# Expert weights in four buffers loaded two experts ahead, with their high halves written by ScalarE

**Profile.** How to read it: one execution, slowest core, us unless ns; L and a number is a source line. 1 busy time by engine, 2 the same in 40 slices (tenths; PEclk the granted TensorE clock), 3 DMA queues, 4 the chain that set the end, 5 groups by cost and what they waited for, 6 DMA issues and landing times.

```text
span 1506.2 us, 22069 instructions
## 1 busy us (share of the span) xinstructions
PE 1406.3 (93%) x6710; PEld 1124.5 (75%) x6710; DVE 1254.7 (83%) x1900; ACT 1035.6 (69%) x1688; POOL 605.3 (40%) x501
## 2 busy tenths in 40 slices
PE   5899999878899999998699999999999999999998
PEld 4788888666688888887477777777777777777776
DVE  5688888576588888886899899898999998998988
ACT  5677777554477677775677777777777777777776
POOL 0333333234333433333044455444555444555443
PEclk9899999889699999998799999999999999999999
DMA  6000000000000000000123322223322223323222
GB/s 247 15 2 0 0 0 0 1 17 0 0 1 1 0 0 0 0 0 1 43 105 110 129 109 105 105 105 117 126 105 105 105 105 122 122 105 105 105 106 97
DMA packets 21676, 94.76 MB, mean 63 GB/s; under 512 B 2960, under 2 KB 3472, under 8 KB 13200
## 3 DMA queue, kind: packets, MB, share of 16 engines
q1 hardware_dynamic: 21648, 94.42, 17.3%
HBM read 92.83 MB, written 1.57 MB: 63 GB/s over the span
## 4 chain that ended last, share of the span: by engine, by line
PE 65%; POOL 12%; DMA 12%; DVE 7%; issue 2%; ACT 1%; POOLq 0%; SPq 0%; DVEq 0%; ACTq 0%
PE banks L173 15%; PE banks L174 14%; PE banks L175 14%; DMA arena_f<-in_ew 11%; POOL arena_f32r L324 6%; PE banks L1032 6%; POOL arena_f32r L321 5%; PE banks L1055 4%; PE banks L1057 3%; PE banks L1051 3%; DVE arena_f L785 3%; PE banks L952 1%; PE banks L959 1%; PE banks L967 1%; DVE arena_f L858 1%
## 5 line engine op out<-in xcount | busy, mean ns | idle before, releaser
L890 DVE TENSOR_TENSOR arena_f<-arena_f 128x1024 f32<-128x1024 f32 x256 | 339.3, 1326 | 60.5 <-ACT arena_f L544 56.7
L544 ACT ACTIVATE arena_f<-banks,arena_f 128x1024 f32<-128x1024 f32 x252 | 282.7, 1122 | 128.4 <-PE banks L175 128.3
L886 DVE TENSOR_TENSOR arena_f32r<-arena_f,arena_f32r 128x1024 fp32r<-128x1024 f32 x256 | 349.8, 1366 | 16.2 <-ACT arena_f32r L529 7.2
L173 PE MATMUL banks<-arena_f32r 128*128 128x512 f32 (+3 forms) x860 | 343.2, 399 | 6.5 <-DVE arena_f32r L886 2.7
L321 POOL TENSOR_TENSOR arena_f32r<-arena_f,constants 128x256 fp32r<-128x256 f32 x128 | 177.4, 1386 | 397.7 <-DMA arena_f<-in_ew 397.7
L174 PE MATMUL banks<-arena_f32r 128*128 128x512 f32 (+3 forms) x860 | 330.0, 384 | 0.0
L175 PE MATMUL banks<-arena_f32r 128*128 128x512 f32 (+3 forms) x860 | 326.9, 380 | 0.0
L529 ACT ACTIVATE arena_f32r<-arena_f 128x1024 fp32r<-128x1024 f32 x256 | 271.6, 1061 | 71.1 <-PE banks L175 69.6
L279 POOL TENSOR_TENSOR arena_f<-arena_f,small 128x512 f32<-128x512 f32 (+2 forms) x192 | 175.3, 935 | 329.2 <-DVE small L704 329.1
L173 PE MATMUL banks<-normed_hi,arena_f32r 128*128 128x512 f32 (+1 forms) x598 | 248.3, 415 | 47.2 <-POOL arena_f32r L324 30.1
L175 PE MATMUL banks<-normed_hi,arena_f32r 128*128 128x512 f32 (+1 forms) x598 | 239.8, 401 | 0.0
(11 more groups left out here) (178 smaller groups left out, 1725.5 us busy)
## 6 DMA issues: line engine op xcount, KB each, us to landing
arena_f<-comb SPq DMA_DIRECT2D x63, 1024.0 KB, 4.8
arena_f<-in_ew SPq DMA_DIRECT2D x64, 257.0 KB, 2.7
arena_f<-in_ffn SPq DMA_DIRECT2D x1, 4630.5 KB, 21.7
arena_f<-in_a SPq DMA_DIRECT2D x1, 2048.0 KB, 10.8
arena_f<-in_tok SPq DMA_DIRECT2D x1, 1024.0 KB, 4.7
arena_f<-in_a SPq DMA_DIRECT2D x1, 1024.0 KB, 7.6
out<-residual SPq DMA_DIRECT2D x2, 512.0 KB, 2.7
comb<-arena_f SPq DMA_DIRECT2D x1, 512.0 KB, 4.2
```

What stands on the lines that cost most here:

```text
L173: pe.matmul(o, w_hi, x_hi, start=start, stop=False, **kw)
L544: g = A(HG[k % 4], bank(4 + 2 * (k % 2), 2), ACT.Gelu, bias=WRAW[i][:, 512 + k // 2:513 + k // 2])
L886: V.tensor_tensor(HLO[k % 2], HG[k % 4], HHI[k % 2].bitcast(F32), ALU.subtract).then_inc(s["hl"], 1)
L890: V.tensor_tensor(HG[k % 4], HG[k % 4], CB[i][:, 1024 * (k % 2):1024 * (k % 2) + 1024], ALU.mult)\
```

**Timings so far.**

| | before |
|---|---|
| time, median of 3 | 1504.65 us |
| profiled execution, span | 1506.2 us |
| TensorE (PE) busy | 1406.3 us, 93% |
| VectorE (DVE) busy | 1254.7 us, 83% |
| ScalarE (ACT) busy | 1035.6 us, 69% |
| GpSimd (POOL) busy | 605.3 us, 40% |
| stretch 760 to 1506 us: PE, DVE, ACT, POOL busy | 710.54, 670.65, 543.70, 362.38 us |
| granted TensorE clock in that stretch | 1.00 |

**Reference program.**

```python
E, H, K = (64, 256, 42)
logits = x @ router_w + router_b
probs = jax.nn.softmax(logits, axis=-1)
top_w, top_idx = jax.lax.top_k(probs, K)
top_w = jax.nn.softmax(top_w, axis=-1)
...
comb = jnp.zeros((N, E), x.dtype).at[jnp.arange(N)[:, None], top_idx].set(top_w)
h = jax.nn.gelu(jnp.einsum('td,edh->teh', xt, w1) + b1, approximate=False)
y = jnp.einsum('teh,ehd->ted', h, w2) + b2
out = jnp.einsum('ted,te->td', y, comb)
```

**Change tried.** There are four weight buffers in place of two, raw and split, and the loops on SyncE, GpSimd, ScalarE and TensorE run over four experts; VectorE's loop stays at two. SyncE requests the weights of expert e + 2 once the fall of step 4e - 5 is done, and then the shares of expert e. ScalarE writes the high part of all 512 weight columns in one copy, for expert e + 2 after the third step of expert e, and for the first four experts ahead of the first GELU. GpSimd writes the low parts alone.

```diff
--- before.py
+++ after.py
@@ -25,6 +25,7 @@
 VC = 6
 LN_EPS = 1e-5
 LAG = 3
+NW = 4
 PW = 256
 P0 = 4 * F0 // 2 + 5
 
@@ -118,7 +119,7 @@
         G = SM[:, 32:64].rearrange("p (b e) -> p b e", b=B)
         LNG, LNB = SM[:, 64:65], SM[:, 65:66]
 
-        WRAW = [fa(6144 + 514 * i, 514) for i in range(2)]
+        WRAW = [fa(6144 + 514 * i, 514) for i in range(NW)]
         HG = [fa(2048 + 1024 * i, 1024) for i in range(4)]
         CB = [fa(10240 + 2048 * i, 2048) for i in range(2)]
         CT = FA[0:E, 14336:14336 + T]
@@ -131,8 +132,8 @@
         EB2 = FA[0:E, 9348:9348 + 128]
         HHI = [ra(1024 * i, 1024) for i in range(2)]
         HLO = [ra(2048 + 1024 * i, 1024) for i in range(2)]
-        WHI = [ra(4096 + 1024 * i, 512) for i in range(2)]
-        WLO = [ra(4608 + 1024 * i, 512) for i in range(2)]
+        WHI = [ra(4096 + 1024 * i, 512) for i in range(NW)]
+        WLO = [ra(4608 + 1024 * i, 512) for i in range(NW)]
         V8 = [SM[:, 184 + 8 * j:192 + 8 * j] for j in range(4)]
         RS16 = SM[:, 80:96]
         MX16 = SM[:, 96:112]
@@ -162,9 +163,9 @@
             rden p_pool zero_banks xtb_hi xtb_lo q_mm q_hi q_lo s_mm nmax exp p_done pt_mm pt_hi pt_lo av o_hi o_lo y_mm y_add
             gate_w gate_mm gate_sum gate_bc gate_g gates diag mod_pe mod w_hi w_lo h1_mm h1_act h1_lo y0_mm res0 ln_gain offset
             ffn_out logit_mm router dist inv_sum shares pair comb comb_t comb_s comb_bc comb_b comb_out
-            wsplit1 wsplit2 h_mm gelu scaled hh hl down final out_done""".split()
+            w_round wsplit1 wsplit2 h_mm gelu scaled hh hl down final out_done""".split()
         s = {k: sem(k) for k in names}
-        wld = [sem(f"ld_expert{i}") for i in range(2)]
+        wld = [sem(f"ld_expert{i}") for i in range(NW)]
         cbd = [sem(f"ld_comb{i}") for i in range(2)]
         block = ctx.enter_context(nc.Block())
 
@@ -234,6 +235,9 @@
                     .then_inc(cbd[i], 16)
             weights(0, 0)
             weights(1, 1)
+            sp.wait_ge(s["res0"], B)
+            weights(2, 2)
+            weights(3, 3)
 
             sp.wait_ge(s["comb_s"], 4)
             sp.dma_start(comb_dram, CT).then_inc(s["comb_out"], 16)
@@ -241,17 +245,19 @@
 
             shares(1, 1)
 
-            def expert(e, i):
-
-
-                sp.wait_ge(s["down"], 4 * e - 5)
-                weights(e, i)
-                sp.wait_ge(s["scaled"], 4 * (e - 1))
-                shares(e, i)
-
-            with sp.Fori(1, E // 2) as pair:
-                expert(2 * pair, 0)
-                expert(2 * pair + 1, 1)
+            def ahead(e, j):
+
+                sp.wait_ge(s["down"], 4 * e - 4)
+                weights(e + 2, j)
+                sp.wait_ge(s["scaled"], 4 * e - 4)
+                shares(e, j % 2)
+
+            with sp.Fori(0, E // 4 - 1) as four:
+                for j in range(4):
+                    ahead(4 * four + 2 + j, j)
+            for e in (E - 2, E - 1):
+                sp.wait_ge(s["scaled"], 4 * e - 4)
+                shares(e, e % 2)
             for half in range(2):
                 sp.wait_ge(s["final"], 2 * half + 2)
                 sp.dma_start(out[:, T // 2 * half:T // 2 * (half + 1)], HT[:, T // 2 * half:T // 2 * (half + 1)])\
@@ -317,24 +323,18 @@
             def split_weights(e, i, w):
 
                 c = slice(256 * w, 256 * w + 256)
-
-                nc.gpsimd.tensor_tensor(WHI[i][:, c], WRAW[i][:, c], ONE.to_broadcast([128, 256]), ALU.mult)\
-                    .then_inc(s["pair"], 1)
-                pool.wait_ge(s["pair"], 2 * e + w + 1)
                 nc.gpsimd.tensor_tensor(WLO[i][:, c], WRAW[i][:, c], WHI[i][:, c].bitcast(F32), ALU.subtract)\
                     .then_inc(s["wsplit2" if w else "wsplit1"], 1)
 
-            for e in range(2):
-                pool.wait_ge(wld[e], 16)
+            for e in range(NW):
+                pool.wait_ge(s["w_round"], e + 1)
                 split_weights(e, e, 0)
                 split_weights(e, e, 1)
-            with pool.Fori(1, E // 2) as pair:
-                for i in range(2):
-                    e = 2 * pair + i
-                    pool.wait_ge(wld[i], 8 * (e - i) + 16)
-                    pool.wait_ge(s["h_mm"], 4 * e - 4)
+            with pool.Fori(1, E // NW) as four:
+                for i in range(NW):
+                    e = NW * four + i
+                    pool.wait_ge(s["w_round"], e + 1)
                     split_weights(e, i, 0)
-                    pool.wait_ge(s["down"], 4 * e - 4)
                     split_weights(e, i, 1)
 
 
@@ -510,6 +510,12 @@
                 ins = A(PR[:, c, :], LG[:, c, :], ACT.Exp, accum_out=RS16[:, c:c + 1])
                 if c % 4 == 3:
                     ins.then_inc(s["dist"], 1)
+            def round_weights(e, i):
+                act.wait_ge(wld[i], 4 * (e - i) + 16)
+                A(WHI[i], WRAW[i][:, 0:512], ACT.Copy).then_inc(s["w_round"], 1)
+
+            for e in range(NW):
+                round_weights(e, e)
             for k in range(4):
                 act.wait_ge(s["h_mm"], k + 1)
                 A(HG[k % 4], bank(4 + 2 * (k % 2), 2), ACT.Gelu, bias=WRAW[0][:, 512 + k // 2:513 + k // 2])\
@@ -536,7 +542,7 @@
             for k in range(3):
                 hi_part(k, k)
 
-            def expert(e, i):
+            def expert(e, i, ahead=False):
                 for k in range(4):
                     m = 4 * e + k
                     act.wait_ge(s["h_mm"], m + 1)
@@ -544,10 +550,15 @@
                     g = A(HG[k % 4], bank(4 + 2 * (k % 2), 2), ACT.Gelu, bias=WRAW[i][:, 512 + k // 2:513 + k // 2])
                     g.then_inc(s["gelu"], 1)
                     hi_part(m - 1, k + 3)
+                    if k == 2 and ahead:
+                        act.wait_ge(s["down"], 4 * e - 4)
+                        round_weights(e + 2, (i + 2) % NW)
             expert(1, 1)
-            with act.Fori(1, E // 2) as pair:
-                expert(2 * pair, 0)
-                expert(2 * pair + 1, 1)
+            with act.Fori(0, E // NW - 1) as four:
+                for j in range(NW):
+                    expert(NW * four + 2 + j, (2 + j) % NW, True)
+            for e in (E - 2, E - 1):
+                expert(e, e % NW)
             hi_part(4 * E - 1, 3)
 
 
@@ -1221,7 +1232,7 @@
                     if k == LAG:
                         pe.wait_ge(s["wsplit2"], e + 1)
                     rise(4 * e + k, k, i)
-                    fall(4 * e + k - LAG, (k - LAG) % 4, i if k >= LAG else 1 - i)
+                    fall(4 * e + k - LAG, (k - LAG) % 4, i if k >= LAG else (i - 1) % NW)
             pe.wait_ge(s["x_lo"], 4 * NC)
             pe.wait_ge(s["wsplit1"], 1)
             pe.wait_ge(s["router"], NC)
@@ -1245,12 +1256,13 @@
             pe.wait_ge(s["wsplit2"], 1)
             fall(0, 0, 0)
             pe.wait_ge(s["comb_b"], NC)
-            expert(1, 1)
-            with pe.Fori(1, E // 2) as pair:
-                expert(2 * pair, 0)
-                expert(2 * pair + 1, 1)
+            for e in range(1, NW):
+                expert(e, e)
+            with pe.Fori(1, E // NW) as four:
+                for i in range(NW):
+                    expert(NW * four + i, i)
             for m in range(4 * E - LAG, 4 * E):
-                fall(m, m % 4, 1, last=m >= 4 * E - 2)
+                fall(m, m % 4, NW - 1, last=m >= 4 * E - 2)
 
 
 def kernel(**inputs):
```

**Predicted.** The prediction took the expert stage as bound by TensorE plus one wait per expert. 1504.65 - 47 + 2 gave 1460 us; with a little more for small new waits it predicted 1461 us, range 1453 to 1478.

**Outcome.** Change in run time: -3.1%.

The changed kernel took 1458.88 us (median of 4 runs, 1456.67 to 1465.88) beside 1505.43 us for the kernel before (4 runs): a ratio of 0.969, 95% interval 0.9656 to 0.9724. The prediction was 1461 us with a range of 1453 to 1478.

A forecast was written before the change was run, and what follows sets the result against it.

The forecast's parts named there:

- the sum: Expert stage, experts 2 to 63: removing an exposed wait of 0.76 us per expert gives 62 x 0.76 = 47 us less.
- the cost given back in the router: Ahead of the first GELU: four ScalarE copies, 4 x 0.55 = 2.2 us, mostly before the router's shares, add about 2 us.
- VectorE kept up: Expert stage: VectorE's eight operations at 1,366 ns make 10.9 us, just under 11.11, and should shorten with GpSimd halved.
- The way to a slower kernel: Expert stage: shares landing over two microseconds after their GELU give experts of 12.0 us, 1515 us total; chance of slower 0.03.

**Why the prediction was right.**

**The main cause.** In the kernel before, the first matmul of each expert from the third on waited for a path that began only when its weight buffer came free: a load of 2.7 us, then GpSimd's high part (1.3 us) and low part (1.5 us). It cost TensorE 0.75 us, 62 times. From the kernel before, the two operations of GpSimd ahead of one expert, TensorE's waits from 760 us on (us in all, times, longest), and a window with the busy times of PE, PEld, DVE, ACT and POOL, granted clock, DMA share and GB/s:

```profile
1007.21 1.30 POOL L321 TENSOR_TENSOR arena_f32r<-arena_f,constants 128x256 fp32r<-128x256 f32 x1 [5.71 <-DMA arena_f<-in_ew]
1008.59 1.50 POOL L324 TENSOR_TENSOR arena_f32r<-arena_f,arena_f32r 128x256 fp32r<-128x256 f32 x1
...
PE banks L173 <- POOL arena_f32r L324: 30.1, 62, 0.6
...
1000.00:1100.00 100.00, 96.12 (x408) 75.44 (x407) 90.11 (x68) 73.97 (x68) 48.28 (x33) 1.00 0.28 105
```

The idle time is 30.1 us and the loss more, 46.5 us: matmuls overlap, and a wait breaks the overlap on both of its sides. From start to start the matmuls around the wait at 1010.21 us are 0.82 and 0.34 us apart, where 0.23 us is the pitch.

With two weight buffers more and the load two experts ahead, the period fell from 11.87 to 11.12 us per expert, which is 48 matmuls at a pitch of 0.2314 us, and TensorE was busy for all of 100.00 us. The forecast took the period and the pure matmul time from the trace of the kernel before (11.87 and 11.11 us), and the sum held: 62 x 0.75 = 46.5 us. The stage of the experts, from its first fall (the matmuls that add to the output) to the end, became 758.47 - 713.65 = 44.8 us shorter.

**That it is the wait, and not which engine does the work,** three runs show. With four buffers but GpSimd writing both parts again, TensorE had no idle time in 500 us, and the stage took 712.39 us, as with the whole change (713.65 us); the kernel took 1466.5 us, and 1457.4 us in the profiled execution. With two buffers, and ScalarE's copy where the change has it, behind the high part of the product, 0.58 us per expert were still lost and the kernel took 1489.6 us, though GpSimd's work was halved. With the same copy moved one place earlier in ScalarE's list, so that it starts as the load lands, the wait vanished and the kernel took 1460.3 us with two buffers. A shorter path or an earlier start does it, and either alone is enough.

The trace of the kernel before shows the gap at each of the 62 experts. The Trainium skill (Perfetto Trace Analysis, Optimization Strategy) says of such consistent bubbles on the engine that should be saturated that they can mean too little room for the next tile, the number of buffers among the reasons. The run with four buffers alone agrees (no gap in 500 us); the run with two buffers and no gap shows that the count was one cure of two here.

**The difference between 46.5 and 44.8 us** is nearly all TensorE's clock, and was not foreseen. Two windows of the changed kernel, in its first falls and a little later, with the granted clock as the third number from the end:

```profile
746.00:749.00 3.00, 3.00 (x8) 2.34 (x7) 2.81 (x4) 1.38 (x2) 0.00 (x0) 0.50 0.58 235
751.00:754.00 3.00, 3.00 (x14) 2.43 (x14) 2.63 (x3) 2.28 (x3) 0.00 (x0) 1.00 0.00 0
```

In the router TensorE had idled for up to 6.4 us at a time. Then eight matmuls ran at a granted clock of 0.50, the lower level of 1.2 GHz, with a pitch of 0.43 us: they took 3.40 us (746.03 to 749.43 us) in place of 1.85 us, so 1.55 us were lost. In the kernel before the granted clock was 1.00 in the same place (748 to 751 us), as it was with four buffers and GpSimd writing both parts (746 to 749 us). The Trainium skill (TensorE: Matmul & The Clock Gate, Part 1) says that an idle array falls to 1.2 GHz and that the number of slow matmuls differs from run to run; the trace agrees on the level with 0.43 us.

**What was wrong: the cost given back in the router.** The forecast added 2 us, because four copies of weights stand on ScalarE ahead of the first GELU, most of it ahead of the router's shares. ScalarE did spend 2.17 us on them, but the stretch from the first router operation to the first fall grew by only 0.35 us. The copies were not on the path: VectorE works through its router operations without a gap (705.45 to 737.67 us), and the trace shows no wait for ScalarE in them. What did move is GpSimd's work. In the kernel before, its first splits had run beside VectorE's preparation of the router, which took 708.71 to 717.29 us; now they come later, and the same preparation took 705.87 to 713.25 us, 1.20 us less. In exchange the low parts (714.58 to 719.77 us) run beside a later step of VectorE: from 717.14 to 719.71 us it took 2.57 us where it had taken 1.13 us. The two make 0.24 of the 0.35 us.

**VectorE kept up,** as was argued: it was busy for 91.50 us in 100. With GpSimd writing both parts at the new pace it stood at 96% and still did not stop TensorE, so the margin was there, but thin.

**The way to a slower kernel did not open, but it was close.** The rival was that VectorE would wait for an expert's shares, because their row is now requested later relative to its expert, and lose 0.13 us per expert; the 12.0 us per expert in that price come from no row. A row landed 4.7 us after its issue, in the median. In the middle of the stage the request went out at 1002.10 us, so by estimate the row came at about 1006.8 us, and VectorE's multiplication, which needs it, started at 1006.96 us. VectorE waited for shares 4 times, 2.6 us in all, and caught up. With GpSimd writing both parts it waited 29 times, 10.7 us in all, and even there TensorE never waited for it.

**How close the forecast came is in part luck.** The profiled executions differ by 47.3 us: the stage gave 44.8 us, the router took 0.35 us back, and the part ahead of the router was 2.8 us shorter. That last part goes with the granted clock, not with the change. From 360 to 420 us it was 0.80 in the kernel before and 0.83 in the changed one, and there the difference arises: the same operation of VectorE started 0.3 us sooner at 346 us and 3.2 us sooner at 454 us. With four buffers and GpSimd writing both parts, which loads the weights at the same places, the clock was 0.91 there and the router started at 703.18 us, sooner still. Two misses also nearly cancel: 47 us of gain less 2 us were forecast, 44.8 us less 0.35 us were measured. So the gain of the stage is explained, and the nearness of 1461 to 1458.88 us is not a measure of how well.

**What to carry to other kernels.**

Where one engine shows the same small gap in every turn of a loop, read the period from two issues and the pure work from its pitch; the difference times the turns is the most that removing the gap can give, however long the path that causes it (46.5 us here, of which 44.8 us came). Then look for the cheapest way to shorten or advance the path by that much: here one copy on ScalarE, put where it can start as the load lands, did what two more buffers did. An instruction's place in an engine's list can decide: behind one operation of 1.06 us the copy started 3.68 us after the load was issued and 0.58 us of the wait stayed; ahead of that operation it started after 2.82 us and none stayed. And before a difference between two kernels is put down to an edit, the granted clock of the part that the edit leaves alone has to be compared.

**What the runs showed of the hardware that was not expected.**

GpSimd and VectorE slow each other; that GpSimd is hit too, and harder, was not expected. In this stretch of the changed kernel VectorE's operations take 1.23 us; the two that start while GpSimd works (1003.16 to 1005.90 us) take 1.28 and 1.60 us.

```profile
1002.59 1.23 DVE L897 TENSOR_TENSOR arena_f32r<-arena_f,arena_f32r 128x1024 fp32r<-128x1024 f32 x1 [0.16 <-ACT arena_f32r L535]
...
1004.12 1.28 DVE L901 TENSOR_TENSOR arena_f<-arena_f 128x1024 f32<-128x1024 f32 x1 [0.29 <-ACT arena_f L550]
1005.38 1.60 DVE L897 TENSOR_TENSOR arena_f32r<-arena_f,arena_f32r 128x1024 fp32r<-128x1024 f32 x1
...
1003.16 2.74 POOL L326 TENSOR_TENSOR arena_f32r<-arena_f,arena_f32r 128x256 fp32r<-128x256 f32 x2 [8.18 <-ACT arena_f32r L515]
```

The other direction is larger: two low parts took 2.74 us on GpSimd here, but 1.24 us in the run with two buffers and the early copy, where VectorE stood idle for 0.79 us of them. The Trainium skill (GPSIMD Engine Reference, 1. Specifications) says that GpSimd shares its SBUF interfaces with VectorE and that they contend when VectorE has two SBUF inputs; both traces agree, with 1.60 us for 1.23 us on one side and more than the double on the other.
